# A macaron block on 8 cores: an end in 128-query tiles, float32 tiles on the diagonal, raw gate/up weights for the last FFN, and new step orders

## The chip, the cores and the metric

One Trainium2 chip, 8 cores, one program. Each core does its own share with no exchange: batch row core // 4, and of every group of 128 tokens its own 32 rows as queries. The time is device microseconds of the slowest core; lower is better. Names below: PE is TensorE, ACT ScalarE, DVE VectorE, POOL GpSimd, SP SyncE (it issues most DMAs).

## The reference

Input x is 2 x 1024 x 256, float32. Three residual steps:

```
x = x + 0.5 * ffn(layernorm(x))
x = x + attn(layernorm(x))        # 16 heads of 128, causal, ALiBi bias
x = x + 0.5 * ffn(layernorm(x))

ffn:  x = fwht(x * SU_ug) / 64
      h = silu(x @ W_gate.T * s_gate) * (x @ W_up.T * s_up)      # 1024 wide
      return fwht(h * SU_dp) / 64 @ W_down.T * s_dn
attn: softmax(clip(q k^T / sqrt(128)) + bias + causal) v, then Wo
```

LayerNorm has no affine part, eps is 1e-5; fwht is a normalized Walsh-Hadamard transform over the last axis.

## The kernel before

A core computes the first FFN and the second LayerNorm for all 1024 tokens of its row (G = 2 groups of 512), since every token is a key, and attention and the second FFN for its Q = 256 own queries. Precision is kept by splitting a float32 operand into a high float32r part (ACT copies and rounds) and a low part (DVE or POOL subtracts), and mm3 (L48 to L52) multiplies high by high, high by low, low by high: three float32r products on the lines L50, L51, L52. Every product that reads fresh data so has a chain behind it: PE into a PSUM bank, ACT's high copy, DVE's difference, PE again.

Attention works on keys and values without Wk and Wv: `a` items fold Wk into the query (q_abs), and the mix step multiplies probabilities with LayerNorm's output (value); `z` items apply Wv afterwards, and `out` applies Wo. The 16 heads go in QUADS = 4 quads of 4 heads, two pairs of heads each. In a quad a score unit u = quad * 8 + g takes 32 own rows of 4 heads (128 queries) of token group g against the g + 1 key tiles of 128 that are not masked; exp, the norm on POOL, turn (transposes of the probabilities into p_t) follow. Steps are:

- scores u, turn u, and mix (quad, half, c): half 0 takes query groups 0 to 3 with 4 key tiles, half 1 groups 4 to 7 with 8. The tiles near the diagonal have 512, 384, 256 and 128 columns; the last has 128. c is one of two halves of the 256 features.
- item z, out: Wv and Wo per pair of heads.
- then the third LayerNorm (residual, ln3_stats, rstd on POOL, ln3_apply, ln3_turn), had2, and per hidden block of 128: up_gate2 (gate and up, 256 columns), silu, hid, split, down2. keep_warm (L977) multiplies keys into a free bank, with no reader, in the waits between.

What each engine does next is written out by hand in five tables: PE_STEPS, ACT_STEPS, DVE_STEPS, POOL_STEPS, SP_STEPS. An engine runs its table in order and stops at a semaphore that isn't there yet, with all behind it. Weights come in a ring of RAW = 3 places, w_raw: SP loads number n + 3 once POOL's split of number n is done (load_weight, L715); ACT makes the high part (L1109), POOL the low one (L795). w_dn, the folded down weights (2 MB with both parts), is spilled to HBM early and reloaded into q_abs1's place as w_dn2 at SP's step exp 25, since q_abs takes its place between. LN1_PARTS has pairs of token tiles 0, 1 and a double part; ln1_turn and had1 exist per part.

## Time and profile before

| | us |
|---|---|
| three timed runs, median (lowest to highest) | 302.58 (301.28 to 303.12) |
| the profiled execution | 300.8 |
| its slowest core, first to last instruction | 299.0 |
| the other cores | 295.6 to 298.6 |
| PE busy | 282.0 (94%) |
| DVE, ACT, POOL busy | 186.5, 138.3, 90.2 |
| granted PE clock, mean of the slowest core | 0.989 |

PE's busy time holds the drain of pipelined products, so the distance from one product's start to the next is the better price of a product, and an idle time of PE in the profile is a little shorter than the gap between starts. A plain float32 product leaves two records in the trace, a transpose one. The kernel falls into the start (to 16 us), the first FFN (to about 102 us, with the first quad's first half laid between), attention (to 272) and the second FFN.

### The profile page before, as it was taken

Reading aid. Unit: us, or ns where it says so; the run is one execution under the profiler, and the core shown is the slowest. Engines: PE = TensorE matmul, PEld = TensorE weight load, DVE = VectorE, ACT = ScalarE, POOL = GpSimd, SP = SyncE. Lnnn points to the kernel's source line nnn. Section 1 sums busy time; section 2 is a strip of 40 time slices with the busy share of each in tenths; the row PEclk is TensorE's granted clock in tenths of the full one; section 3 lists DMA queues with packets and bytes.
Section 4 is the critical chain, followed back from the end, with each engine's and each line's share of the span. In section 5 each row is a group of like instructions: output and inputs, shape, how many; then the busy total and the mean of one; then the engine's idle time right before and its main releaser. Section 6 shows DMA issues by size and latency. Waiting matters only on the chain.

```text
span 299.0 us, 4778 instructions; the slowest of 8 cores (295.6 to 299.0 us)
## 1 busy us (share of the span) xinstructions
PE 282.0 (94%) x1783; PEld 251.7 (84%) x1783; DVE 186.5 (62%) x433; ACT 138.3 (46%) x282; POOL 90.2 (30%) x91
## 2 busy tenths in 40 slices
PE   6698999999999888998999999999998999999996
PEld 2596887998799878878889999899987989887995
DVE  2859977816746755978547769546764686326443
ACT  1364645420662354677444566236653365122341
POOL 1656002131012204585047632016473062001000
PEclk9699999999999999999999999999999999999999
DMA  6980000065200002223023210002392000000001
GB/s 165 319 283 8 2 0 0 3 200 232 79 0 2 4 16 71 52 68 93 2 71 97 82 36 2 0 0 47 107 297 79 0 1 3 2 0 0 2 0 35
DMA packets 7846, 18.40 MB, mean 62 GB/s; under 512 B 1040, under 2 KB 1808, under 8 KB 7440
## 3 DMA queue, kind: packets, MB, share of 16 engines
q1 hardware_dynamic: 7536, 17.96, 19.8%
q8 instruction: 14, 0.23, 0.3%
q10 hardware_dynamic: 288, 0.14, 0.2%
q14 instruction: 8, 0.07, 0.1%
HBM read 15.48 MB, written 2.36 MB: 60 GB/s over the span
## 4 chain that ended last, share of the span: by engine, by line
PE 79%; DVE 9%; DMA 4%; ACT 3%; issue 3%; POOL 1%; POOLq 0%; SPq 0%; ACTq 0%; DVEq 0%
PE bank L50 23%; PE bank L52 22%; PE bank L51 22%; PE bank L866 4%; PE bank L402 2%; DMA xs<-in_x 2%; DMA w_raw<-in_wo 2%; DVE y L327 1%; PE bank L990 1%; PE bank L919 1%; PE bank L340 1%; PE bank L908 1%; DVE bank L447 1%; DVE prob L1272 1%; DVE bank L1268 1%
## 5 line engine op out<-in xcount | busy, mean ns | idle before, releaser
L795 POOL TENSOR_TENSOR w_split<-w_raw,w_split 128x512 fp32r<-128x512 f32 x28 | 35.9, 1293 | 36.0 <-ACT w_split L1109 35.9
L801 POOL TENSOR_SCALAR prob<-prob,inv_sum 128x128 f32<-128x128 f32 (+7 forms) x32 | 24.2, 757 | 60.1 <-DVE inv_sum L1373 60.1
L50 PE MATMUL bank<-keys,q_abs 128*128 128x512 f32 (+3 forms) x96 | 34.6, 361 | 2.2 <-DVE minus_max L1272 1.3
L50 PE MATMUL bank<-ffn_y_t,w_ug 128*128 128x512 f32 (+1 forms) x100 | 35.6, 356 | 1.2 <-DVE keys L460 1.0
L1131 ACT ACTIVATE prob<-prob,minus_max 128x128 f32<-128x128 f32 (+7 forms) x32 | 24.8, 775 | 23.6 <-DVE minus_max L1272 23.4
L52 PE MATMUL bank<-ffn_y_t,w_ug 128*128 128x512 f32 (+1 forms) x100 | 35.0, 350 | 0.0
L51 PE MATMUL bank<-ffn_y_t,w_ug 128*128 128x512 f32 (+1 forms) x100 | 34.9, 349 | 0.0
L50 PE MATMUL bank<-p_t,value 128*128 128x512 f32 (+1 forms) x96 | 33.2, 346 | 0.9 <-DVE p_t L1284 0.8
L52 PE MATMUL bank<-p_t,value 128*128 128x512 f32 (+1 forms) x96 | 33.3, 347 | 0.0
L51 PE MATMUL bank<-p_t,value 128*128 128x512 f32 (+1 forms) x96 | 33.2, 345 | 0.0
L52 PE MATMUL bank<-keys,q_abs 128*128 128x512 f32 (+3 forms) x96 | 32.9, 342 | 0.0
L51 PE MATMUL bank<-keys,q_abs 128*128 128x512 f32 (+3 forms) x96 | 32.8, 342 | 0.0
L1284 DVE TENSOR_TENSOR p_t<-bank,p_t 128x512 fp32r<-128x512 f32 (+3 forms) x48 | 25.0, 551 | 11.1 <-ACT p_t L1144 10.8
L1292 DVE TENSOR_TENSOR mixed<-bank,mixed 128x512 fp32r<-128x512 f32 x16 | 11.1, 691 | 29.1 <-ACT mixed L1152 29.1
L1268 DVE TENSOR_SCALAR bank<-bank 128x512 f32<-128x512 f32 (+3 forms) x48 | 26.9, 560 | 3.6 <-PE bank L52 3.5
L1144 ACT ACTIVATE p_t<-bank 128x512 fp32r<-128x512 f32 (+3 forms) x48 | 21.4, 485 | 6.5 <-PE bank L866 6.5
L50 PEld LDWEIGHTS bank<-ffn_y_t,w_ug 128*128 128x128 f32 x100 | 19.0, 190 | 4.9 <-DVE keys L460 1.4
L1109 ACT ACTIVATE w_split<-w_raw 128x512 fp32r<-128x512 f32 x28 | 17.0, 625 | 11.5 <-PE bank L52 7.8
L447 DVE SCALAR_TENSOR_TENSOR bank<-bank,vec,ffn_silu 128x512 f32<-128x512 f32 (+1 forms) x24 | 16.0, 669 | 9.9 <-PE bank L52 7.4
L866 PE MATMUL bank<-mats,prob 128*128 128x128 f32 x144 | 21.0, 274 | 1.0 <-DVE p_t L1284 1.0
L50 PEld LDWEIGHTS bank<-keys,q_abs 128*128 128x128 f32 x96 | 18.1, 189 | 4.3 <-DVE minus_max L1272 1.6
L319 POOL TENSOR_TENSOR ln_rstd<-ln_var,minus_half 128x2 f32<-128x2 f32 (+1 forms) x10 | 7.2, 720 | 47.3 <-DVE ln_var L312 47.3
(136 smaller groups left out, 713.2 us busy)
## 6 DMA issues: line engine op xcount, KB each, us to landing
w_raw<-in_wv SPq DMA_DIRECT2D x8, 256.0 KB, 2.9
w_raw<-in_wo SPq DMA_DIRECT2D x8, 256.0 KB, 3.0
w_dn_spill<-q_abs SPq DMA_DIRECT2D x1, 2048.0 KB, 10.6
q_abs<-w_dn_spill SPq DMA_DIRECT2D x1, 2048.0 KB, 10.4
raw_ug<-in_ug SPq DMA_DIRECT2D x3, 512.0 KB, 10.9
w_raw<-in_wq SPq DMA_DIRECT2D x6, 256.0 KB, 3.2
w_raw<-in_wk SPq DMA_DIRECT2D x6, 256.0 KB, 2.7
raw_dn<-in_dn SPq DMA_DIRECT2D x1, 1024.0 KB, 13.2
```

Of the source, the lines that this page charges most:

```text
L50: nc.tensor.matmul(out, lhs[HI], rhs[HI], start=start, stop=False, **kw)
L51: nc.tensor.matmul(out, lhs[HI], rhs[LO], start=False, stop=False, **kw)
L52: return nc.tensor.matmul(out, lhs[LO], rhs[HI], start=False, stop=stop, **kw)
L447: self.nc.vector.scalar_tensor_tensor(ps, ps, self.vec[:, VEC_UP + j:VEC_UP + j + 1], self.silu[:, n % 2, :], ALU.mult, ALU.mult).then_inc ...
L795: nc.gpsimd.tensor_tensor(split(*a, LO), w_raw[:, n % RAW, :], split(*a, HI).bitcast(F32), ALU.subtract).then_inc(w_lo, 1)
L801: nc.gpsimd.tensor_scalar(row, row, inv_sum[:, u % KT:u % KT + 1], 1.0, ALU.mult, ALU.mult)\
L866: last = nc.tensor.transpose(turn_bank(k)[:, i * P:(i + 1) * P], prob[:, u % PROBS, t * P:(t + 1) * P], ident)
L1109: nc.scalar.activation(split(kind, pair, HI), w_raw[:, n % RAW, :], ACT.Copy).then_inc(w_hi, 1)
L1131: nc.scalar.activation(row, row, ACT.Exp, scale=-1.0, bias=minus_max[:, g:g + 1], accum_out=row_sum[:, g:g + 1]).then_inc(exp_done, 1)
L1144: nc.scalar.activation(turned_place(u, n, HI), turn_bank(k)[:, 0:cols] .rearrange("p (t q) -> p t q", q=P), ACT.Copy).then_inc(t_hi, 1)
L1268: nc.vector.tensor_scalar(ps, ps, CLIP, -CLIP, ALU.min, ALU.max).then_inc(clip_done, 1)
L1284: nc.vector.tensor_tensor(turned_place(u, n, LO), turn_bank(k)[:, 0:cols] .rearrange("p (t q) -> p t q", q=P), turned_place(u, n, HI).bitc ...
```

## The change

- Diagonal tiles: the last key tile of each mix step, 128 columns, is one float32 product of unsplit tiles (corner_v, corner_p) instead of a triple. The score of g = 0 is two float32 products (first_abs, first_keys) instead of two triples. ACT makes the unsplit copies, one more each; DVE and POOL split less.
- The last quad's mix result is kept unsplit (last_mixed), and z for its two pairs is computed in float32 from raw Wv (last_v), 128 queries at a time: last_z t, last_out t. The Wv weights of pairs 6 and 7 leave the weight ring.
- The third LayerNorm, Hadamard and the first EARLY = 4 gate/up blocks are done tile by tile in float32, on gate/up weights loaded a second time into prob's free places (raw_ug2). Blocks 4 to 7 run as before on 256 queries. The two tiles' results lie in banks 4 and 5.
- keep_warm goes. The start does ln1_turn 0, had1 0, ln1_turn 1, had1 1. All five tables have new orders. A scratch size for dynamic DMA is set to 4096.

```diff
 PE_STEPS = [
-    ("warm_up",), ("ln1_turn", 0), ("ln1_turn", 1), ("had1", 0), ("had1", 1), ("up_gate", 0, 0), ("up_gate", 0, 1),
+    ("warm_up",), ("ln1_turn", 0), ("had1", 0), ("ln1_turn", 1), ("had1", 1), ("up_gate", 0, 0), ("up_gate", 0, 1),
...
-    ("out", 4), ("turn", 29), ("mix", 3, 0, 0), ("out", 5), ("turn", 30), ("turn", 31), ("mix", 3, 0, 1),
-    ("mix", 3, 1, 0), ("mix", 3, 1, 1), ("item", "z", 3, 6, None), ("item", "z", 3, 7, None), ("out", 6), ("out", 7),
-    ("keep_warm", 5, 9), ("ln3_turn", 0), ("keep_warm", 5, 4), ("had2", 0), ("keep_warm", 5, 4), ("up_gate2", 0),
...
+    ("mix", 3, 0, 0), ("out", 4), ("turn", 29), ("out", 5), ("mix", 3, 0, 1), ("turn", 30), ("turn", 31),
+    ("last_z", 0), ("mix", 3, 1, 0), ("last_out", 0), ("mix", 3, 1, 1), ("ln3_turn", 0), ("last_z", 1), ("had2", 0),
+    ("up_gate2", 0), ("last_out", 1), ("up_gate2", 1), ("up_gate2", 2), ("down2", 0), ("ln3_turn", 1),
+    ("up_gate2", 3), ("had2", 1), ("down2", 1), ("down2", 2), ("up_gate2", 4), ("down2", 3), ("up_gate2", 5),
+    ("down2", 4), ("up_gate2", 6), ("down2", 5), ("up_gate2", 7), ("down2", 6), ("up_gate2", 8), ("up_gate2", 9),
+    ("down2", 7), ("up_gate2", 10), ("down2", 8), ("up_gate2", 11), ("down2", 9), ("down2", 10), ("down2", 11),
...
+EVENTS = [(j, t) for t in range(QT) for j in range(EARLY)] + [(j, None) for j in range(EARLY, JC)]
...
+    def pe_up_gate(self, pe, e, raw_block):
+        (j, t), width = EVENTS[e], self.width(e)
...
+                if t is not None:
+                    at = (c * 2 + s) * P
+                    last = self.nc.tensor.matmul(ps, raw_block(j)[:, at:at + P], self.y_raw[:, t, c, :],
+                                                 start=(c == 0), stop=(c == DC - 1))
...
+                elif kind == "exp" and a[0] == (QUADS - 1) * KT + 2:
+                    for pair in (PAIRS - 2, PAIRS - 1):
+                        sp.dma_start(last_v[:, pair % 2, :], w_views["v"][pair]).then_inc(last_v_in, 16)
+                elif kind == "turn" and a[0] in (UNITS - 3, UNITS - 2):
+                    row = a[0] - (UNITS - 3)
+                    sp.wait_ge(t_done, through(TURNS, lambda e: e[0] == a[0]))
+                    sp.dma_start(prob[:, a[0] % PROBS, :].rearrange("p (j n) -> p j n", j=2),
+                                 ug_v[:, 2 * row:2 * row + 2, :]).then_inc(raw_ug2_in[row], 16)
...
+                        if g == 0:
+                            last = nc.tensor.matmul(bank[m % 2][:, 0:P],
+                                                    first_abs[:, quad % 2, c, :, :].rearrange("p h r -> p (h r)"),
+                                                    first_keys[:, c, :], start=(c == 0), stop=(c == DC - 1))
...
+                    if t == tiles - 1:
+                        last = nc.tensor.matmul(bank[4 + c][:, 512 - P:512], corner_v[:, half, c * P:(c + 1) * P],
+                                                corner_p[:, half, :], start=False, stop=True)
...
+            def last_z(t):
+                pe.wait_ge(last_v_in, 32)
...
+                            last = nc.tensor.matmul(last_z_ps(t, pair % 2 * 2 + i).rearrange("p (g r) -> p g r", r=OWN),
+                                                    last_v[:, pair % 2, at:at + DH], rhs,
...
+                if quad == QUADS - 1:
+                    nc.scalar.activation(last_mixed[:, half, c, :], bank[4 + c], ACT.Copy).then_inc(raw_mixed, 1)
+                    return
...
+            def had2_copy(t):
+                act.wait_ge(had2_done, t + 1)
+                ps = had_out().rearrange("p (c q) -> p c q", c=DC)
+                nc.scalar.activation(y_raw2[:, t, :, :], ps, ACT.Copy).then_inc(y2_raw, 1)
+                act.wait_ge(s_done, len(PIECES))
+                nc.scalar.activation(y_t2[:, HI, :, t * P:(t + 1) * P], ps, ACT.Copy).then_inc(y2_hi, 1)
```

What the orders come to, at three places. PE at the start, before (own_x is the warm-up, mats,y are transposes, signed,had the Hadamard products):

```order
L975 MATMUL bank<-own_x 128x512 x3
L340 MATMUL bank<-mats,y 128x128 x8
L402 MATMUL bank<-signed,had 128x256 x16
L50 MATMUL bank<-ffn_y_t,w_ug 128x256
L51 MATMUL bank<-ffn_y_t,w_ug 128x256
```

and now:

```order
L1183 MATMUL bank<-own_x 128x512 x3
L348 MATMUL bank<-mats,y 128x128 x4
L410 MATMUL bank<-signed,had 128x256 x8
L348 MATMUL bank<-mats,y 128x128 x4
L410 MATMUL bank<-signed,had 128x256 x8
L52 MATMUL bank<-ffn_y_t,w_ug 128x256
L53 MATMUL bank<-ffn_y_t,w_ug 128x256
```

Half of the transposes and Hadamard products now stand ahead of the second half's. SP behind the loads of pair 4's weights (in_wv, in_wo are raw Wv and Wo; w_dn_spill is the reload), before:

```order
L719 DMA w_raw<-in_wv 128x512 [waits weight_lo]
L719 DMA w_raw<-in_wo 128x512 [waits weight_lo] x2
L756 DMA q_abs<-w_dn_spill 128x4096 [waits spilled,scores_done]
L719 DMA w_raw<-in_wo 128x512 [waits weight_lo]
L719 DMA w_raw<-in_wv 128x512 [waits weight_lo] x2
L760 DMA out<-out_sb 128x256 [waits y_out] x2
```

and now:

```order
L866 DMA w_raw<-in_wv 128x512 [waits weight_lo]
L866 DMA w_raw<-in_wo 128x512 [waits weight_lo] x4
L903 DMA q_abs<-w_dn_spill 128x4096 [waits spilled,scores_done]
L866 DMA w_raw<-in_wv 128x512 [waits weight_lo]
L907 DMA last_v<-in_wv 128x512 x2
L911 DMA prob<-in_ug 128x2x512 [waits turned_done] x2
L915 DMA out<-out_sb 128x256 [waits y_out] x2
```

Four loads of Wo stand together ahead of the reload, where one of them (Wo for pair 6) stood behind it, and two loads of Wv left the ring for last_v. PE from the last out product to the second FFN, before (keys is keep_warm):

```order
L52 MATMUL bank<-w_split,q_t 128x256
L981 MATMUL bank<-keys 128x512 x9
L340 MATMUL bank<-mats,y 128x128 x4
L981 MATMUL bank<-keys 128x512 x4
L402 MATMUL bank<-signed,had 128x256 x8
L981 MATMUL bank<-keys 128x512 x4
L50 MATMUL bank<-ffn_y_t,w_ug 128x256
```

and now, from the last product of mix 3,1,1 (a corner) to the first gate/up event (y_raw,prob) and the first product of last_out 1:

```order
L1043 MATMUL bank<-corner_p,corner_v 128x128
L1166 MATMUL bank<-mats,y 128x128 x2
L1139 MATMUL bank<-last_mixed,last_v 128x128 x8
L1174 MATMUL bank<-signed,mats 128x128 x3
L1174 MATMUL bank<-signed,minus_had 128x128
L518 MATMUL bank<-y_raw,prob 128x128 x4
L52 MATMUL bank<-w_split,q_abs 128x256
```

The filler is gone, and the z products of the second tile stand between the first tile's transposes and its Hadamard products.

## Rows read from the trace of the kernel before

**Rows 1.** The page, parts 1 and 2: busy time, and tenths in 40 slices.

```profile
PE 282.0 (94%) x1783; PEld 251.7 (84%) x1783; DVE 186.5 (62%) x433; ACT 138.3 (46%) x282; POOL 90.2 (30%) x91
...
PE   6698999999999888998999999999998999999996
...
PEclk9699999999999999999999999999999999999999
```

**Rows 2.** Waits of PE: who waited for whom; total us, times, longest.

```profile
PE bank L340 <- DVE y L327: 4.6, 4, 2.7
...
PE bank L50 <- DVE minus_max L1272: 1.3, 1, 1.3
...
PE bank L50 <- DVE q_abs L1246: 0.9, 1, 0.9
PE bank L50 <- DVE p_t L1284: 0.8, 1, 0.8
```

**Rows 3.** Timeline behind 267.8: start, us, engine, line, operation, shapes, count, idle before.

```profile
267.85 0.28 PE L52 MATMUL bank<-mixed,w_split 128*128 128x256 f32 x1
...
268.17 0.60 ACT L1124 ACTIVATE q_t<-bank 128x512 fp32r<-128x512 f32 x1
...
268.82 0.39 PE L50 MATMUL bank<-w_split,z_t 128*128 128x256 f32 x1 [0.69 <-DVE z_t L1246]
...
271.80 2.23 PE L981 MATMUL bank<-keys 128*128 128x512 f32 x9
...
272.57 0.42 DVE L1305 TENSOR_TENSOR own_x<-bank,own_x 128x256 f32<-128x256 f32 x1
...
275.11 0.44 PE L340 MATMUL bank<-mats,y 128*128 128x128 f32 x2 [0.36 <-DVE y L327]
...
276.52 1.23 PE L402 MATMUL bank<-signed,had 128*128 128x256 f32 x8
...
278.77 0.39 PE L50 MATMUL bank<-ffn_y_t,w_ug 128*128 128x256 f32 x1
...
295.86 0.28 PE L52 MATMUL bank<-q_abs,ffn_hid_t 128*128 128x256 f32 x1
```

**Rows 4.** Timeline of PE at 260, float32r products.

```profile
259.61 0.27 PE L51 MATMUL bank<-p_t,value 128*128 128x256 f32 x1
259.73 0.28 PE L52 MATMUL bank<-p_t,value 128*128 128x256 f32 x1
259.84 0.23 PE L50 MATMUL bank<-p_t,value 128*128 128x128 f32 x1
...
260.13 0.45 PE L50 MATMUL bank<-p_t,value 128*128 128x512 f32 x1
```

**Rows 5.** Timeline of PE at 82: float32 products, then float32r.

```profile
81.77 2.05 PE L919 MATMUL bank<-own_raw,first_w 128*128 128x128 f32 x16
83.58 0.37 PE L50 MATMUL bank<-q_abs,value 128*128 128x256 f32 x1
83.78 0.28 PE L51 MATMUL bank<-q_abs,value 128*128 128x256 f32 x1
```

**Rows 6.** Timeline from 226 to 229, ACT and PE.

```profile
226.47 0.63 ACT L1109 ACTIVATE w_split<-w_raw 128x512 fp32r<-128x512 f32 x1 [2.85 <-DMA w_raw<-in_wo]
227.01 0.26 ACT L1144 ACTIVATE p_t<-bank 128x128 fp32r<-128x128 f32 x1
...
228.99 0.39 PE L50 MATMUL bank<-keys,q_abs 128*128 128x256 f32 x1 [1.30 <-DVE minus_max L1272]
```

**Rows 7.** Timeline of the start, POOL, DVE and PE.

```profile
5.36 0.72 POOL L319 TENSOR_TENSOR ln_rstd<-ln_var,minus_half 128x2 f32<-128x2 f32 x1 [4.53 <-DVE ln_var L312]
...
8.21 0.73 DVE L327 TENSOR_SCALAR y<-xs,ln_mean_var,ln_rstd 128x256 f32<-128x256 f32 x2
...
12.15 3.76 PE L402 MATMUL bank<-signed,had 128*128 128x256 f32 x16
...
15.71 0.41 PE L50 MATMUL bank<-ffn_y_t,w_ug 128*128 128x256 f32 x1
```

More of the change, by code:

```diff
@@ new lines @@
+    ("down", 9, 1), ("down", 10, 1), ("turn", 1), ("down", 11, 1), ("down", 12, 1), ("turn", 2), ("down", 13, 1),
+    ("down", 14, 1), ("turn", 3), ("down", 15, 1), ("ln2_turn", 1), ("mix", 0, 0, 0), ("mix", 0, 0, 1),
+    ("ln2_turn", 2), ("item", "q", 0, 0, 1), ("item", "q", 0, 1, 1), ("item", "a", 0, 0, 1), ("item", "a", 0, 1, 1),
+    ("item", "a", 0, 2, 1), ("item", "a", 0, 3, 1), ("scores", 4), ("item", "q", 1, 2, None), ("scores", 5),
+    ("item", "a", 1, 4, None), ("item", "a", 1, 5, None), ("turn", 4), ("item", "q", 1, 3, None), ("scores", 6),
@@ L493, in build @@
         near_bias = sb("near_bias", [P, 2 * P])
+        corner_v, corner_p = sb("corner_v", [P, 2, D]), sb("corner_p", [P, 2, P])
+        last_v, minus_had = sb("last_v", [P, 2, 512]), sb("minus_had", [P, P])
+        first_keys, first_abs = sb("first_keys", [P, DC, P]), sb("first_abs", [P, 2, DC, QUAD, OWN])
         own_x = sb("own_x", [P, QT, D])
@@ new lines, in ln3_turn, with had2 @@
+            def ln3_turn(t):
+                pe.wait_ge(ln3.y_done, t + 1)
+                if t == 0:
+                    pe.wait_ge(last_z_lo, 1)
+                else:
+                    pe.wait_ge(y2_lo, t)
+                for c in range(DC):
+                    last = nc.tensor.transpose(turned3(t, c), y3[:, t, c * P:(c + 1) * P], ident)
+                last.then_inc(ln3.turned, 1)
+            def had2(t):
+                pe.wait_ge(minus_had_set, 1)
+                pe.wait_ge(signed2_done, t + 1)
+                for c, i in [(0, 0), (0, 1), (1, 0), (1, 1)]:
+                    last = nc.tensor.matmul(had_out(i), minus_had[:, :] if c and i else raw_had, signed2[:, t, c, :],
+                                            start=(c == 0 and i == 0), stop=(c == DC - 1), skip_group_check=True)
+                last.then_inc(had2_done, 1)
@@ L1013, in _ @@
                 elif kind == "had2":
-                    ffn2.pe_had(pe, 0, slice(0, Q), bank[6:8], had, signed2, ln3.lo_done, False)
+                    had2(*a)
+                elif kind == "last_z":
+                    last_z(*a)
+                elif kind == "last_out":
+                    last_out(*a)
                 elif kind == "ln2_turn":
@@ L1085, in own_raw_part @@
                                                 .rearrange("p (g r) -> p g r", r=OWN), own, ACT.Copy)
+                if part == 0:
+                    for c in range(DC):
+                        last = nc.scalar.activation(first_keys[:, c, :], bank[6 + c][:, 0:P], ACT.Copy)
                 last.then_inc(own_raw_done, 1)
@@ L1123, in item @@
                     return
+                if kind == "a" and part != 1:
+                    width = Q if part is None else Q // 2
+                    first = item_bank(kind, quad, ab, part)[:, 0:2 * width].rearrange("p (a q) -> p a q", a=2)
+                    nc.scalar.activation(first_abs[:, quad % 2, :, ab % QUAD, :], first[:, :, 0:OWN], ACT.Copy)
                 nc.scalar.activation(item_place(kind, quad, ab, part, HI),
```

500 lines of the change are left out of this document (322 added, 178 removed), and 10 rows, old and new, of tables (DVE_STEPS, PE_STEPS).

## The prediction

> **What bounds the kernel now.** I read the page first: TensorE (PE) is busy for 282.0 of 299.0 us, its digits fall below 9 only in slices 1, 2, 4, 14 to 16, 19, 31 and 40 (7.5 us each), and its granted clock stands at full speed in every slice but the second [rows 1]. The reader is to see a kernel in which nothing but PE's queue matters: a change pays only if PE issues less work or waits less. So I went next to the list of who waited for whom on PE. Outside the start (4.6 us for y) its waits are few and short: 1.3 us for minus_max, 0.9 us for q_abs and 0.8 us for p_t are among the longest [rows 2]. That list leaves out the 17 keep_warm products (L981), which are counted as busy. The timeline of the end shows them: the last out product is issued by 271.80, and the first gate/up product of the second FFN starts at 278.77 [rows 3]. Of these 6.97 us only four transposes and eight had products (L402), some 1.4 us, are work. The chain there is serial: residual, statistics, transpose, sign, Hadamard, split.
>
> All sums below go against the profiled execution: its slowest core spans 299.0 us and it took 300.8; the three timed runs have the median 302.58, so I subtract the same amount from 302.58.
>
> **Prices.** A float32r product costs its distance to the next start: 0.12 us for 256 columns, and a whole triple of 128 columns takes 0.29 us (259.84 to 260.13) [rows 4]; three times half of 0.12 would be 0.18, so small products do not shrink in proportion. A plain float32 product of 128 columns leaves two records: 16 records of L919, 8 products, run from 81.77 to 83.58, and the first float32r product behind them takes 0.20 instead of 0.12, together 1.89 us or 0.23 each [rows 5]. So one float32 product is 0.06 cheaper than a triple at 128 columns, but two of them (0.46) are dearer than one triple at 256 columns (0.36).
>
> The Trainium skill (FP8 and Floating Point Precision, section TensorE Precision Notes) says that true FP32 takes four passes through the array. Read as four passes against the three of a split, each diagonal tile would get a third dearer, not cheaper: an estimate by it is 0.39 against 0.29, so 16 corners would cost 1.6 us where my sum below saves 1.0. The row for L919 agrees with four passes of 128 columns, but the row for the triple shows what the rule alone does not tell of this kernel, that three passes of 128 columns already cost 0.29.
>
> **1. Diagonal tiles (corner_p, corner_v) and first score (first_abs, first_keys).** Sixteen mix steps each exchange a triple for one float32 product: 16 x 0.06 = -1.0 us. Four scores with g = 0 exchange two triples (0.58) for two products (0.46): -0.5 us. ScalarE (ACT) pays with some 27 small copies, at 0.26 us as the 128x128 p_t row [rows 6], 7 us in all. ACT is 46% busy [rows 1] and most copies lie beside saturated PE work; I cost them at nothing, and keep up to 2 us of them for places where items and scores follow each other closely.
>
> **2. Weight ring.** Before, SyncE issues the 2 MB reload of w_dn2 ahead of the load of Wo for pair 6. ACT then sits 2.85 us until that load lands, turn 24's p_t copy stands behind it, VectorE's (DVE's) biasing behind that, and PE waits 1.30 at 228.99 [rows 6]. After it four Wo loads are out before the reload, two Wv splits (ACT, POOL and their ring places) are gone, and ACT's split of Wo 5 stands behind turn 23. What follows on ACT are rows that already hold their data. I take the whole wait back: -1.4 us with the longer distance between starts. The two last_v loads and the two half-megabyte raw_ug2 loads are queued behind the reload or turn 29 and 30, more than 15 us ahead of their users. If the reload were still in front, the 1.4 us stays.
>
> **3. Other step orders.** ln2_turn 1, four transposes of 0.11, moves into the 0.8 us wait for p_t ahead of the first mix [rows 2]: -0.4. Behind it the wait for own_raw only shifts. The waits in slices 14 to 19, of which q_abs with 0.9 is one [rows 2], hang on the chains item, copy, difference, whose lengths do not change; turn 4 later on DVE and scores 8 earlier might fill up to 1 us, and the added copies might cost as much: 0, with 1.5 us either way.
>
> **4. Start.** rstd of the first pair is ready at 6.08, but its apply waits until 8.21 behind the second pair's statistics [rows 7]. With consts ahead, which waits for two small loads whose landing no row here shows, apply 0 starts between 6.1 and 8.2; I take it 0.5 us earlier and had1 0 fills PE's wait for y. But pair 1's statistics, hence POOL's rstd, fall behind apply 0 by about 1 us, and PE runs had1 1 before its first gate/up product. Of 16 L402 products that stand between 12.15 and 15.71 [rows 7], eight move ahead of ln1_turn 1; the second pair is 1 to 1.3 us later. Net -0.4 us, between -1.3 and +0.8.
>
> **5. The end.** Work added: the z products of the last quad go from 24 of 256 columns (2.9 us) to 16 float32 (3.7): +0.8. Hadamard, 8 of 256 to 8 float32 (1.0 to 1.8): +0.9. Gate/up blocks 0 to 3, 48 of 256 to 32 float32 (5.7 to 7.4): +1.7. Together +3.4 us; projection and down products are the same in number.
> Waits removed: the 5.6 us of filler and waiting between 271.80 and 278.77, the 0.7 us for z_t (0.85 between starts) [rows 3], and, as an estimate, 0.2 before the third mix: -6.7.
> Waits that come instead, walked through in PE's new order:
> - mix 3,1,0 needs turn 31 split. ACT now takes the last_mixed copy and one corner copy first (0.60 and 0.26); last_z 0 (1.8 us) covers most: 0.7 left.
> - tile 0: last_out 0, then mix 3,1,1 (4.7 us) covers residual, statistics, rstd and apply; the same chain took from 272.57 to 275.11, 2.5 us [rows 3]. No wait. ACT's table load lies under mix 3,1,0.
> - up_gate2 0 directly behind had2 0: drain 0.3 (267.85 to ACT at 268.17), one 256-column copy 0.4: 0.75. The same before up_gate2 4, where only down2 1 and 2 cover: 0.6.
> - ln3_turn 1 behind last_out 1: 2.5 us of chain against up_gate2 1, 2 and down2 0 (2.2 us): 0.5, and its hid chain, which stands behind this apply on DVE, delays up_gate2 3 by 0.25.
> - the last down2 has two down2 steps (1.4 us) ahead of it instead of three: 0.25.
> Sum 3.05. End: 3.4 - 6.7 + 3.05 = -0.25 us. So much of the old wait is bought back with dearer products that I expect the headline part to bring almost nothing by itself.
>
> **Sum.** -1.5 (1) -1.4 (2) -0.4 (3) -0.4 (4) -0.25 (5) = -3.95, call it -4.0 us: 302.6 - 4.0 = 298.6 us, 1.3% faster.
>
> **Rivals.**
> *A, waits move, time stays.* ACT's 7 us of new copies land between items and scores, the start loses what it won, the end keeps 2 us more of waits than I count. For it: PE waited there already. Against: in slices 20 to 30 PE stays at 9 [rows 1]. Each of the three is worth 1 to 2 us; two of them leave 298.6 + 3 = 301.6, within 1%. Here belongs also the price of float32: at a third over a triple, the corners lose 16 x 0.16 = 2.6 us against my sum and the four first scores, at 0.78 instead of 0.46 each, 1.3 us: 302.5. Chance of all this 28%, of which the dearer price, against the row, 4%. (It is the rule of the Trainium skill named above, as read there.)
> *B, more waits go than I count.* The waits of slices 14 to 19 (four of them at digit 8, each short of 0.75 to 1.5 us, some 3.5 us together) largely vanish and tile 1's chains hide better: 298.6 - 3.5 = 295. For it: all five step tables changed. Against: the chains there are through ACT and DVE, which get no less work. Chance 20%.
> *C, slower: the clock.* keep_warm is gone, and the end is now small products with waits in between. At the start the engine had run three warm-up products and then idled, and its clock fell to half (0.6 in the second slice) [rows 1]; the 16 L402 products then took 3.6 us from 12.15 to 15.71 [rows 7], 0.22 each, waits included, instead of 0.12. If the end drops to half clock, every us of it that the lower clock rules loses about 0.45 us. It decides against the change once some 16 us of the end run at 1.2 GHz: 7 us lost, 298.6 + 7.2 = 305.8. Against: the waits that I find are under 1 us each, and PE kept full clock through 1.3 us at 229 and through slices 14 to 19. Chance 6%; a short drop (3 us lost) falls into A.
>
> **How the numbers follow.** Forecast (gain of 1% to 2%, near 298.6) 46%, B 20%, A 28%, C 6%. About 1% is what a measurement of this kernel can tell from no change; the limit is 299.6. The forecast's own range, 297 to 300, puts about 6 of its 46 above 299.6: faster 0.60 (40 + 20), same 0.33, slower 0.07. The range from 294.5 to 302.5 leaves out C and the far ends of A and B, 2 in 10.
>
> **What would show it.** Right: two-record products at 0.11 a record for corner_p; no ACT wait for w_raw near 226 and no PE wait over 0.5 us near 229; first gate/up product of the first FFN between 14.5 and 15.6; PE waits in the end for y_raw (two of about 0.7), y (0.5) and p_t (0.7), about 3 us with the small ones; clock full from the third slice on; the end from the first transpose of turn 30 to the last down product, which starts at 295.86 before [rows 3], about a quarter us shorter once mix 3,0,1 is counted to both. Wrong: a wait of over 1 us for prob (raw_ug2 late), a wait for last_v, a clock below 1 after 250, new waits in slices 20 to 29, or a mix whose last float32 product takes over 0.3 us.

## The result, and the profile after

The changed kernel took 298.2 us (median of four runs, 297.1 to 298.6) beside 301.9 (four runs, 301.1 to 303.1) of the kernel before, a ratio of 0.988 [0.984, 0.992]. A second set gave 298.1 beside 300.4, a ratio of 0.991 [0.988, 0.994]. The brackets are 95% intervals. Executions in which one die ran clearly longer than the other at a lower clock are left out of all times and ratios. The forecast was 298.6 us, 1.3% faster. The time held; the terms under it did not all hold, and that they came out at the forecast together is luck. Most of what follows is about that.

The page of the changed kernel, parts 1 and 2 (slowest core, 296.3 us), against [rows 1]:

```profile
span 296.3 us, 4826 instructions; the slowest of 8 cores (291.9 to 296.3 us)
...
PE 283.2 (96%) x1774; PEld 254.3 (86%) x1774; DVE 181.7 (61%) x434; ACT 142.1 (48%) x320; POOL 85.8 (29%) x90
...
PE   6699999999999998979999999999999999999996
...
PEclk9668999999999999988999999999999999999999
```

TensorE (PE) is busy 1.2 us longer in a span 2.7 us shorter. Busy time includes stretches at a lower clock: the PEclk digits are low in slices 2, 3 and 4, where before only slice 2 was, and lower again in slices 18 and 19 (126 to 141 us), where before there was full clock. The digits 8 of before in slices 4, 14, 15, 19 and 31 have gone; slice 18 has a new 7.

PE's waits, against [rows 2]:

```profile
PE bank L348 <- DVE y L335: 1.8, 1, 1.8
PE bank L410 <- DVE signed L368: 1.8, 2, 1.1
...
PE bank L1031 <- DVE p_t L1529: 1.2, 1, 1.2
PE bank L52 <- DVE q_abs L1491: 0.9, 1, 0.9
PE bank L518 <- ACT y_raw L1386: 0.7, 2, 0.5
...
PE bank L1008 <- DVE minus_max L1517: 0.3, 1, 0.3
```

The 1.3 us for minus_max near 229 is gone, as forecast, and so is a wait of 1.0 us for keys at 29.71, which the prediction did not name. In the kernel before it was:

```profile
29.71 0.50 PE L50 MATMUL bank<-ffn_y_t,w_ug 128*128 128x512 f32 x1 [1.00 <-DVE keys L460]
```

A wait for p_t of 1.2 us, before the transposes of turn 5, is the longest one behind the start.

The end of the changed kernel, PE's timeline (float32r products left out), against [rows 3]:

```profile
266.99 1.95 PE L1139 MATMUL bank<-last_mixed,last_v 128*128 128x128 f32 x16
268.78 0.83 PE L1174 MATMUL bank<-signed,mats 128*128 128x128 f32 x6
269.45 0.39 PE L1174 MATMUL bank<-signed,minus_had 128*128 128x128 f32 x2
270.31 1.16 PE L518 MATMUL bank<-y_raw,prob 128*128 128x128 f32 x8 [0.47 <-ACT y_raw L1386]
...
275.37 0.44 PE L1166 MATMUL bank<-mats,y 128*128 128x128 f32 x2 [0.33 <-DVE y L335]
...
278.86 1.16 PE L518 MATMUL bank<-y_raw,prob 128*128 128x128 f32 x8 [0.27 <-ACT y_raw L1386]
```

Between starts the waits are 0.64 at 270.31, 0.49 at 275.37 and 0.43 at 278.86. With 0.34 for p_t at 256, 0.31 before had2 of tile 1 and 0.19 before the last down product, that makes 2.4 us, where step 5 wrote 3.05. The clock is full there (1.00 from 250 to 296). Sixteen records of z products (L1139) take 1.79 us to the next start, 0.22 a product.

The start, PE's timeline, against [rows 7]:

```profile
8.39 0.63 PE L348 MATMUL bank<-mats,y 128*128 128x128 f32 x4 [1.79 <-DVE y L335]
10.13 2.05 PE L410 MATMUL bank<-signed,had 128*128 128x256 f32 x8 [1.11 <-DVE signed L368]
12.30 1.12 PE L348 MATMUL bank<-mats,y 128*128 128x128 f32 x4
14.07 2.08 PE L410 MATMUL bank<-signed,had 128*128 128x256 f32 x8 [0.66 <-DVE signed L368]
15.95 0.41 PE L52 MATMUL bank<-ffn_y_t,w_ug 128*128 128x256 f32 x1
...
20.50 0.40 PE L52 MATMUL bank<-ffn_y_t,w_ug 128*128 128x512 f32 x1
```

The first gate/up product comes at 15.95 (15.71 before), and behind it the 256-column products stand 0.21 apart instead of 0.12 until 19.79. The first 512-column product is at 20.50; in the profile of before it was at 18.75.

Windows of the changed kernel (columns: us, busy time of PE, PEld, DVE, ACT, POOL, then the granted clock, DMA share, GB/s):

```profile
10.00:19.00 9.00, 8.09 (x35) 7.43 (x36) 4.81 (x9) 3.38 (x7) 5.30 (x6) 0.50 1.00 323
...
132.50:135.50 3.00, 3.00 (x16) 3.00 (x15) 1.69 (x6) 1.71 (x5) 2.39 (x3) 0.50 0.21 75
136.00:140.00 4.00, 3.97 (x35) 3.79 (x34) 3.06 (x8) 3.68 (x10) 2.11 (x3) 1.00 0.44 131
```

The granted clock is at its lower level (0.50, 1.2 GHz) for 10.2 us from 9.5 in this core, where before it was 6.8 us, and again for 3.4 us from 132.4.

Since the cores start at different times, I compare stretches between products that both kernels have, each the median of 8 cores, in us:

| | to first 512-column product | from it to first fold | to first keys by w_split | to first mixed by w_split | to last product |
|---|---|---|---|---|---|
| before | 18.05 | 32.62 | 64.36 | 42.18 | 137.19 |
| changed (second profile) | 19.07 | 31.24 | 63.86 | 41.88 | 134.09 |
| changed, start order of before | 16.75 | 31.25 | 63.87 | 41.89 | 134.10 |
| changed, diagonal split again | 19.23 | 31.25 | 64.28 | 42.20 | 135.95 |
| before, reload later | 16.75 | 32.62 | 64.35 | 42.18 | 136.33 |
| before, statistics 3 earlier | 17.45 | 31.96 | 64.34 | 42.17 | 137.06 |
| before, new start order | 18.56 | 32.62 | 64.33 | 42.18 | 137.01 |
| changed, start filled | 17.12 | 31.23 | 63.87 | 41.88 | 134.09 |
| changed, start and scores 8 filled | 17.20 | 31.24 | 63.86 | 41.85 | 134.08 |

The first fold is the first Hadamard product on q_abs; "by w_split" marks the first product of that tile with w_split. All columns but the first repeat within some 0.1 us from core to core, with these exceptions: the fourth is 1.2 to 1.5 us longer in cores whose clock drops near 130, the last one differs by 1.1 us between the cores of the kernel before (by up to 1.6 in the runs with its end order), and single cores were once 0.7 and 1.0 us longer in the fourth and the second. The row of the second profile is used, since in the first one all cores had a granted clock of 0.81 from about 23 us on, for 15 us on one die and 6 on the other, which no other profile showed.

### The profile page after: what moved, and what is told of

Same layout as the page of the kernel before. It is cut to its first block, busy times and chain, and to the rows that moved or that the text cites. A ratio compares the mean times of both kernels' runs of the same rounds, so it can differ in the third digit from the quotient of the medians.

```text
span 296.3 us, 4826 instructions; the slowest of 8 cores (291.9 to 296.3 us)
## 1 busy us (share of the span) xinstructions
PE 283.2 (96%) x1774; PEld 254.3 (86%) x1774; DVE 181.7 (61%) x434; ACT 142.1 (48%) x320; POOL 85.8 (29%) x90
## 4 chain that ended last, share of the span: by engine, by line
PE 84%; DVE 6%; issue 5%; ACT 2%; DMA 2%; POOLq 0%; POOL 0%; ACTq 0%; DVEq 0%
PE bank L52 24%; PE bank L53 23%; PE bank L54 23%; PE bank L1031 5%; DMA mats<-in_c_mats 2%; PE bank L410 1%; PE bank L1088 1%; PE bank L518 1%; PE bank L1192 1%; DVE p_t L1529 1%; PE bank L1077 1%; PE bank L1043 1%; DVE y L335 1%; PE bank L348 1%; DVE prob L1517 0%
## 5 line engine op out<-in xcount | busy, mean ns | idle before, releaser
L953 POOL TENSOR_TENSOR w_split<-w_raw,w_split 128x512 fp32r<-128x512 f32 x26 | 33.4, 1289 | 36.0 <-ACT w_split L1320 36.0
L52 PE MATMUL bank<-keys,q_abs 128*128 128x512 f32 (+2 forms) x88 | 32.4, 368 | 0.9 <-DVE q_abs L1491 0.9
L54 PE MATMUL bank<-keys,q_abs 128*128 128x512 f32 (+2 forms) x88 | 30.8, 350 | 0.0
L1529 DVE TENSOR_TENSOR p_t<-bank,p_t 128x384 fp32r<-128x384 f32 (+3 forms) x48 | 24.0, 530 | 11.0 <-ACT p_t L1361 10.8
L53 PE MATMUL bank<-keys,q_abs 128*128 128x512 f32 (+2 forms) x88 | 30.7, 349 | 0.0
L52 PE MATMUL bank<-p_t,value 128*128 128x512 f32 (+2 forms) x80 | 29.7, 371 | 0.4 <-DVE p_t L1529 0.4
L54 PE MATMUL bank<-p_t,value 128*128 128x512 f32 (+2 forms) x80 | 28.9, 361 | 0.0
L53 PE MATMUL bank<-p_t,value 128*128 128x512 f32 (+2 forms) x80 | 28.8, 360 | 0.0
L52 PE MATMUL bank<-ffn_y_t,w_ug 128*128 128x512 f32 (+1 forms) x68 | 27.2, 400 | 0.0
L53 PE MATMUL bank<-ffn_y_t,w_ug 128*128 128x512 f32 (+1 forms) x68 | 27.0, 398 | 0.0
L54 PE MATMUL bank<-ffn_y_t,w_ug 128*128 128x512 f32 (+1 forms) x68 | 27.0, 397 | 0.0
L1361 ACT ACTIVATE p_t<-bank 128x384 fp32r<-128x384 f32 (+3 forms) x48 | 21.1, 469 | 4.5 <-PE bank L1031 4.5
L1320 ACT ACTIVATE w_split<-w_raw 128x512 fp32r<-128x512 f32 x26 | 15.8, 628 | 8.6 <-PE bank L54 7.8
L52 PEld LDWEIGHTS bank<-keys,q_abs 128*128 128x128 f32 x88 | 16.7, 189 | 2.5 <-DVE q_abs L1491 1.1
L1031 PEld LDWEIGHTS bank<-mats,prob 128*128 128x128 f32 x144 | 16.8, 143 | 2.1 <-issue 1.4
L54 PEld LDWEIGHTS bank<-keys,q_abs 128*128 128x128 f32 x88 | 16.7, 189 | 1.8
L52 PEld LDWEIGHTS bank<-p_t,value 128*128 128x128 f32 x80 | 15.1, 188 | 3.5 <-issue 1.1
```

The source lines that it names most:

```text
L52: nc.tensor.matmul(out, lhs[HI], rhs[HI], start=start, stop=False, **kw)
L53: nc.tensor.matmul(out, lhs[HI], rhs[LO], start=False, stop=False, **kw)
L54: return nc.tensor.matmul(out, lhs[LO], rhs[HI], start=False, stop=stop, **kw)
L953: nc.gpsimd.tensor_tensor(split(*a, LO), w_raw[:, n % RAW, :], split(*a, HI).bitcast(F32), ALU.subtract).then_inc(w_lo, 1)
L1031: last = nc.tensor.transpose(turn_bank(k)[:, i * P:(i + 1) * P], prob[:, u % PROBS, t * P:(t + 1) * P], ident)
L1320: nc.scalar.activation(split(kind, pair, HI), w_raw[:, n % RAW, :], ACT.Copy).then_inc(w_hi, 1)
```

## The experiments

Twelve runs follow; they were taken in three sets of four, each set on another chip. Ratios are to the kernel before, in the same set. Where two changed kernels of different sets are compared, it is by these ratios. In the edits, ... stands for lines left out, and table lines are shown in part.

**The changed kernel again**, with no edit.

> The changed kernel as it is, to be measured beside the runs below. Both theories: 0.988 of before, some 298 us. Theory K (clock): in half or more of the cores the half clock at the start lasts 6.8 to 10.2 us, and the first 512-column product starts at 18 to 20.5 us, later than the 16 to 19 of before. Theory O (order): it is later in all cores whatever the clock.

Ratio 0.991 [0.988, 0.994]. The half clock of the start lasted 10.2 us in three cores, 6.8 in three, 3.4 in two, and the latter two reached the first 512-column product at 16.8 and 17.4, the others at 17.7 to 20.5: later with the clock (theory K), and not in all cores alike. The drop near 130 was there in cores 2, 3 and 4, and their fourth stretch was 43.4 us beside 41.85 in the others.

**The changed kernel with the start order of before.**

```diff
-    ("warm_up",), ("ln1_turn", 0), ("had1", 0), ("ln1_turn", 1), ("had1", 1),
+    ("warm_up",), ("ln1_turn", 0), ("ln1_turn", 1), ("had1", 0), ("had1", 1),
-    ("zeros",), ("ln1_stats", 0), ("consts",), ("ln1_apply", 0), ("ln1_stats", 1), ("ln1_turn", 0), ("ln1_apply", 1),
+    ("zeros",), ("ln1_stats", 0), ("ln1_stats", 1), ("ln1_apply", 0), ("consts",), ("ln1_apply", 1), ("ln1_turn", 0),
```

(and ACT's table as PE's.)

> The changed kernel with the start order of before on PE, ACT and DVE (both LN1 pairs' statistics, both transposes, then both Hadamards). Theory K: PE has 16 Hadamard products in one piece ahead of the first gate/up product, so the clock comes back after 3.4 or 6.8 us and not after 10.2; the first 512-column product starts about 1 us earlier in the median core, and the kernel is 0.5 to 1 us faster than a_again (0.985 of before). Rival (my prediction's step 4): the new start order saves 0.4 us, so this kernel is 0.4 us slower than a_again.

295.2 us, ratio 0.981 [0.978, 0.984], 2.9 us faster than the changed kernel in the same set. The first 512-column product comes at 16.75 instead of 19.07, and no core is at half clock for more than 6.8 us in the start. The new start order costs 1%, three times and more what theory K gave it, and is the one part of the change that loses. The slowest core of a_again is both a late one in the start (20.46) and one that drops near 130; the slowest of this profile comes to the same product at 18.57.

**The kernel before with only the new start order** (the same edit the other way).

> The kernel before with nothing but the new start order. Theory K: 0.5 to 1 us slower than before (ratio 1.002 to 1.004), first 512-column product about 1 us later in the median core. Rival (step 4 of the prediction): 0.4 us faster.

Ratio 1.006 [1.002, 1.009], 1.8 us slower, where theory K said 0.5 to 1. Core 4 shows the same picture as the changed kernel:

```profile
8.57 0.63 PE L340 MATMUL bank<-mats,y 128*128 128x128 f32 x4 [2.17 <-DVE y L327]
10.31 2.05 PE L402 MATMUL bank<-signed,had 128*128 128x256 f32 x8 [1.11 <-DVE signed L360]
12.48 1.11 PE L340 MATMUL bank<-mats,y 128*128 128x128 f32 x4
14.25 2.08 PE L402 MATMUL bank<-signed,had 128*128 128x256 f32 x8 [0.66 <-DVE signed L360]
16.12 0.41 PE L50 MATMUL bank<-ffn_y_t,w_ug 128*128 128x256 f32 x1
```

Four cores had 10.2 us of half clock and reached the first 512-column product at 19.7 to 20.7; three cores had none and reached it at 16.0 to 16.6. The four are those whose first transposes start at 8.3 to 8.6, the three start them at 6.7 to 7.3. In the kernel before, six cores that start them at 7.7 to 9.1 had 6.8 us of half clock, the other two 3.4, and none more. So the order alone brings the long low stretch, but only in the cores that start their transposes late; why they do (when their input lands) is not traced here.

**The changed kernel with its start filled.** Reader-less products of zeros (into a free bank, with a result that nothing uses) stand in the waits, and WARM_UP is 4 instead of 3.

```diff
-    ("warm_up",), ("ln1_turn", 0), ("had1", 0), ("ln1_turn", 1), ("had1", 1),
+    ("warm_up",), ("ln1_turn", 0), ("fill", 1, 1), ("had1", 0), ("fill", 1, 1), ("ln1_turn", 1), ("fill", 3, 1), ("had1", 1),
+                for _ in range(products):
+                    nc.tensor.matmul(bank[b], zeros[:, 0:P], zeros, start=True, stop=True)
```

> The changed kernel with four warm-up products instead of three and three products without a reader laid into PE's waits between ln1_turn 0, had1 0, ln1_turn 1 and had1 1. Theory K: the half clock at the start shrinks to 3.4 us or vanishes in most cores, the first 512-column product starts near 16.4 us in them, and the kernel is 1 to 2 us faster than a_again. Rival: the start is bound by the chain through DVE and POOL, the fillers change the clock but not the time, or delay the chain by their own 0.9 us each.

Ratio 0.981 [0.978, 0.985], 3.1 us faster than the changed kernel. The order is the changed one, only the fillers are added, and no core was at half clock in the start; the latest core reaches the first 512-column product at 18.1 instead of 20.5. That shows the clock, not the order of the work, to be what the new start loses by.

**Diagonal tiles and first scores split again** in the changed kernel (the four edits to PE, ACT, POOL and DVE undone), here PE's:

```diff
-                    if t == tiles - 1:
-                        last = nc.tensor.matmul(bank[4 + c][:, 512 - P:512], corner_v[:, half, c * P:(c + 1) * P],
-                                                corner_p[:, half, :], start=False, stop=True)
-                        continue
```

> The changed kernel with its diagonal tiles and first scores split again: triples of float32r in place of the plain float32 products, and without the extra copies on ScalarE. Theory (step 1 of the prediction): 16 corners lose 0.07 each (0.29 to 0.30 a triple against 0.22) = 1.1 us, four first scores get two triples of 0.29 for two products of 0.22 to 0.23 = 0.5, so 1.6 us slower, 299.7 against 298.1. Rival, the four-pass reading (a plain product costs a third more than its triple): this kernel would be 2.6 + 1.3 = 3.9 us faster, 294.2. Second rival, the copies: ScalarE's 7 us of extra copies cost as much as the products save: within 0.5 us of 298.1. In the profile, a corner triple should stand 0.29 to 0.30 from the next start.

Ratio 0.998 [0.996, 1.001], so 0.7% slower than the second set of the changed kernel and 1.0% slower than the first: 2 to 3 us. The stretches of the table add to 0.42 + 0.32 + 1.86 = 2.6 us, all of them behind the first score, and that is the better figure for step 1. PE's timeline there:

```profile
262.78 0.22 PE L52 MATMUL bank<-p_t,value 128*128 128x128 f32 x1
262.83 0.28 PE L53 MATMUL bank<-p_t,value 128*128 128x128 f32 x1
262.95 0.28 PE L54 MATMUL bank<-p_t,value 128*128 128x128 f32 x1
263.06 0.33 PE L52 MATMUL bank<-w_split,q_abs 128*128 128x256 f32 x1
263.23 0.27 PE L53 MATMUL bank<-w_split,q_abs 128*128 128x256 f32 x1
```

The triple takes 0.28 and the product behind it 0.17, together 0.45. The same place in the changed kernel:

```profile
260.53 0.38 PE L1043 MATMUL bank<-corner_p,corner_v 128*128 128x128 f32 x2
260.67 0.36 PE L52 MATMUL bank<-w_split,q_abs 128*128 128x256 f32 x1
260.87 0.28 PE L53 MATMUL bank<-w_split,q_abs 128*128 128x256 f32 x1
```

It takes 0.14 and 0.20, together 0.34, and so it is at the seven corners that a float32r product follows: 0.11 to 0.12 saved. At the other nine, which stand before transposes or another float32 product, the corner takes 0.22, and the saving is about 0.08. A first score takes 0.36 and then 0.21 where the split one takes 0.62 and 0.17: 0.22 saved and up to 0.3 in quads 2 and 3, while the one of quad 1 lies in a wait. By these starts the corners save 1.5 us where the prediction had 1.0, and three first scores 0.8 where it had 0.5 for four. That is 2.3 of the 2.6 us; the rest I did not take apart. The copies on ACT cost nothing that shows.

**The changed kernel without tile-wise gate/up blocks** (EARLY = 0, 8 blocks of 256 queries, z, Hadamard and out still by tiles).

```diff
-EARLY = 4
+EARLY = 0
-    ("up_gate2", 0), ("last_out", 1), ("up_gate2", 1), ("up_gate2", 2), ("down2", 0), ("ln3_turn", 1),
-    ("up_gate2", 3), ("had2", 1), ("down2", 1), ("down2", 2), ("up_gate2", 4), ("down2", 3), ("up_gate2", 5),
...
+    ("last_out", 1), ("ln3_turn", 1), ("had2", 1), ("up_gate2", 0), ("up_gate2", 1), ("up_gate2", 2), ("up_gate2", 3),
...
```

> The changed kernel with no tile-wise gate/up blocks: all 8 hidden blocks of the second FFN on split operands and 256 queries, while float32 z, Hadamard and the two out steps by tile stay. By the prices of step 5 its gate/up work is 1.7 us less (48 products of 256 columns at 0.12 for 32 float32 at 0.23). Theory A (the raw blocks hide the chain of tile 1): it waits behind last_out 1 for ln3 of tile 1 (2.5 us), then for sign, Hadamard, high copy and difference (2.3 us), with nothing to lie under; some 4 us more of waits than the changed kernel, so 2 to 3 us slower: 300.5. Rival B (the dearer products buy back what the waits cost): within 0.7 us of 298.1. Rival C: the longer waits drop the granted clock to half for the blocks behind them, and it ends 5 us or more slower, 303 or above.

Ratio 1.006 [1.003, 1.008], slower than the kernel before, and 4.3 to 5.2 us slower than the changed one by the two ratios of that. The last stretch is 4.4 us longer (138.47). PE's timeline behind the last out product, core 0:

```profile
272.95 0.44 PE L1164 MATMUL bank<-mats,y 128*128 128x128 f32 x2 [2.47 <-DVE y L333]
274.20 1.62 PE L1172 MATMUL bank<-signed,mats 128*128 128x128 f32 x6 [0.81 <-ACT signed L1414]
...
277.45 0.58 PE L52 MATMUL bank<-q_abs,w_ug 128*128 128x256 f32 x1 [1.21 <-DVE q_abs L1593]
```

Waits of 2.47, 0.81 and 1.21 us, and behind them 6.8 us at half clock in every core. The waits of theory A and the clock of rival C both came, and the size lies between theirs (2 to 3, and 5 or more). By step 5's prices the gate/up blocks are 1.7 us cheaper here; the waits and the clock take that back and 4.4 more.

**The kernel before without keep_warm.**

```diff
-    ("keep_warm", 5, 9), ("ln3_turn", 0), ("keep_warm", 5, 4), ("had2", 0), ("keep_warm", 5, 4), ("up_gate2", 0),
+    ("ln3_turn", 0), ("had2", 0), ("up_gate2", 0),
```

> The kernel before with its 17 keep_warm products taken out and nothing else. Theory: the wait behind the last out product is then 5.6 us of nearly bare idle time in three pieces, and the granted clock drops to half for the Hadamard products and the first hidden blocks: at 10 us of half clock some 4.5 us slower than the kernel before, 305.5. Rival: short products between the waits are enough and the clock stays: within 0.5 us of 301.0. If the clock drops here, the changed kernel keeps it because its end waits are under 0.8 us each; if it doesn't, the removal of keep_warm was free in any order.

Ratio 1.008 [1.006, 1.011], 2.5 us slower. Every core fell to half clock for 6.8 or 10.2 us from 271 to 276 on:

```profile
273.46 0.41 PE L340 MATMUL bank<-mats,y 128*128 128x128 f32 x2 [2.37 <-DVE y L327]
...
275.65 1.50 PE L402 MATMUL bank<-signed,had 128*128 128x256 f32 x8 [0.98 <-DVE signed L360]
278.09 0.58 PE L50 MATMUL bank<-ffn_y_t,w_ug 128*128 128x256 f32 x1 [0.93 <-DVE ffn_y_t L416]
```

The expectation had the clock right and its price too high (4.5 us). The last stretch is 2.5 us longer too (139.69). keep_warm was doing work. The two ends that drop, this one and the one without tile-wise blocks, both have an idle wait over 2 us and others near 1; the changed kernel, at full clock without keep_warm, has none over 0.5 us.

**The kernel before with the reload of w_dn2 two exp steps later.**

```diff
-                elif kind == "exp" and a[0] == (QUADS - 1) * KT + 1:
+                elif kind == "exp" and a[0] == (QUADS - 1) * KT + 3:
```

> The kernel before with one edit: the reload of the folded down weights is issued two exp steps later, behind the weight loads of the ring. Theory (step 2): the reload in front of the load of Wo for pair 6 is the cause of ScalarE's 2.85 us and of TensorE's 1.30 at 228.99; both go, 1.4 us faster than the kernel before, 299.6 against 301.0, with no TensorE wait over 0.5 us near 229. Rival: ScalarE stands there for the order alone, and the load is only what came last: TensorE still waits 1 us or more near 229 and the time is within 0.4 us of the kernel before.

Ratio 0.998 [0.995, 1.001]: not told from no change by its time. The trace is clearer. In its slowest core ACT's wait is 0.71 us instead of 2.85:

```profile
225.01 0.63 ACT L1109 ACTIVATE w_split<-w_raw 128x512 fp32r<-128x512 f32 x1 [0.71 <-DMA w_raw<-in_wo]
```

PE's wait there is gone in seven of eight cores (0.26 us in the eighth), and the median last stretch falls from 137.19 to 136.33. The cause is as step 2 had it; its size is 0.9 us in the median core. In the profile of the kernel before, PE's wait near 229 is 1.30 us in core 0, which the prediction was read from, but nothing to 1.0 us in the other seven, and core 0's last stretch lies 1.6 above 136.33.

**The kernel before with statistics 3 one step earlier on DVE.**

```diff
-("hid", 1), ("hid_lo", 1), ("ln1_stats", 3), ("hid", 2),
+("hid", 1), ("ln1_stats", 3), ("hid_lo", 1), ("hid", 2),
```

> The kernel before with one swap in VectorE's table: statistics 3 ahead of the second difference of the first FFN (hid_lo 1) instead of behind it. Theory: TensorE's stall of 1.16 us at 29.71 (it waits for the difference behind the four applies of pair 2 and 3) goes with this swap alone, since VectorE then fills its 0.66 us wait for ScalarE's copy with the statistics; the stretch from the first 512-column gate/up product to the first fold product falls from 32.6 to 31.3 us, and the kernel is 1.3 us faster, a ratio of 0.996. Rival: the swap moves the applies by only 0.6 us, and the rest of the stall comes from other moves (the start, POOL's order): 32.0 us in that stretch, a ratio of 0.998 or above.

Ratio 0.998 [0.996, 1.000], 0.6 us. The stretch to the first fold went from 32.62 to 31.96, half of the way to 31.24. The stall is still there, shorter:

```profile
29.75 0.50 PE L50 MATMUL bank<-ffn_y_t,w_ug 128*128 128x512 f32 x1 [0.35 <-DVE keys L460]
```

The rival was the nearer one. The other 0.7 us come from moves around it that I did not take apart; the start order, which the rival names too, is not among them, since the stretch stays at 32.62 with the new order in the kernel before and at 31.25 with the old one in the changed kernel.

**Fillers around scores 8**, in the changed kernel with the start order of before: three 512-column products of keys ahead of it, five behind.

```diff
-    ("scores", 7), ("scores", 8), ("turn", 5),
+    ("scores", 7), ("keep_warm", 7, 3), ("scores", 8), ("keep_warm", 7, 5), ("turn", 5),
```

> The changed kernel with the start order of before and, new, eight reader-less products of keys of 512 columns in bank 7 in the two waits around scores 8 (three ahead of it, five behind it). Theory: the half clock at 126 to 134 that 3 of 8 cores showed comes from these waits; with them filled no core shows it, the stretch from quad 0's first key by w_split product to the first mixed one is 41.85 us in all cores (43.2 where it drops now), and since only the slowest cores count the kernel gains 0.5 to 1.4 us on the one with the start order alone: ratio 0.978 against 0.981. Rival: the eight products (1.9 us) are not covered, the stretch is 42.5 or more in every core and the ratio 0.982 or above.

```profile
127.78 0.84 PE L1187 MATMUL bank<-keys 128*128 128x512 f32 x3
128.57 0.68 PE L1008 MATMUL bank<-first_keys,first_abs 128*128 128x128 f32 x4
129.01 1.41 PE L1187 MATMUL bank<-keys 128*128 128x512 f32 x5
130.58 0.85 PE L1031 MATMUL bank<-mats,prob 128*128 128x128 f32 x6 [0.16 <-DVE p_t L1542]
```

No core's clock dropped there, and the fourth stretch is 41.8 to 41.9 in all eight cores. The fillers are hidden: 0.16 us of wait is left behind them. In the six profiles of kernels with the changed order and these waits unfilled, 15 of 48 cores dropped; in this one and the next two, none of 24. So the waits around scores 8 cause the drop. Yet the ratio, 0.982 [0.981, 0.984], is no better than the 0.981 without them. In this profile the slowest cores are the ones whose start was at half clock for 6.8 us; whether the two sets differ by enough to hide a gain of up to 1 us stays open.

**Both filled, with the start order of before, and with the changed one.** WARM_UP 4, three start fillers and the eight around scores 8.

> As the one before (start order of before, eight products around scores 8), and the start filled too: WARM_UP 4 and three reader-less float32 products between the transposes and the Hadamard products. Theory: no core shows half clock in the start, the 16 Hadamard products take 2.0 us instead of 3.1 to 3.6, and the first 512-column product starts at a median of 15.8 us instead of 16.8: ratio 0.975. Rival: each filler is 0.9 us and stands ahead of a product that is already due, so what the clock gives back is spent: median 16.8, ratio 0.978.

> The changed kernel with its own new start order, start fillers (WARM_UP 4, three float32 products) and the eight products around scores 8. Against the one before it tells the two start orders apart with the clock held at full speed. Theory: with the clock held the new order is worth nothing, as the second pair's statistics are the last to come in either order: within 0.5 us of the one with the old order and fillers. Rival: Hadamard of pair 0 under the wait for pair 1 gives 1 us: ratio 0.003 lower than with the old order.

Ratios 0.979 [0.977, 0.980] and 0.978 [0.977, 0.980]: 294.0 and 293.8 us beside 300.5. The two start orders are the same once the clock is held, as the theory for the second said. For the first the rival was the nearer one: the theory had a median of 15.8 and a ratio of 0.975. Against the run before, with only scores 8 filled, the first 512-column product is no earlier in the median (17.15 and 17.20 beside 17.27), but its latest core comes at 18.1 and 17.6 instead of 19.0, and the slowest core is what the metric counts. The spans of the better one lie between these two:

```profile
core 0: 291.7 us, clock 0.998
...
core 3: 290.2 us, clock 0.998
```

They lie within 1.5 us, those of the changed kernel within 4.4. The second of the two differs from the kernel with its start filled only by the fillers around scores 8: 0.978 beside 0.981, some 0.9 us, with intervals that overlap. This version is 1.3% faster than the changed kernel by the second set's ratio and 2.2% faster than the kernel before.

## Why the prediction was right, and where it was not

The sum said -3.95 us, and the two sets say -3.6 and -2.7 by their ratios. The step that failed is step 4, the start: it was to gain 0.4 us and costs 1.8 to 2.9. The terms:

| step | predicted | measured | from |
|---|---|---|---|
| 1, diagonal tiles and first scores | -1.5 | -2.6 | split again, sum of three stretches |
| 2, weight ring | -1.4 | -0.9 | reload later, last stretch |
| 3, other orders | -0.4 | -1.4 to the first fold, about 0 behind it | the table |
| 4, start | -0.4 (-1.3 to +0.8) | +1.8 to +2.9 | the two start runs |
| 5, end | -0.25 | about -0.4 | last stretch less 1 and 2 |

They add to -3.5 or -2.4. The total came out near the forecast because steps 1 and 3 gave some 2 us more, step 2 gave 0.5 less, and step 4 took 1.8 to 2.9 us where it was to give 0.4. These errors have nothing to do with each other, so the near total is luck and does not confirm the sum.

**Step 1** had the mechanism and a size too small. I priced the triple by its distance to the next start and the float32 product by a long row of them [rows 4, 5], and left out the product behind each. A float32 product that float32r products follow takes 0.34 with the product behind it, a triple 0.45. The four-pass estimate, by which undoing this part would have made the kernel 3.9 us faster, falls: it became 2 to 3 us slower. What the Trainium skill (FP8 and Floating Point Precision, TensorE Precision Notes) counts is passes, and the trace prices a single 128-column float32 product below three float32r ones.

**Step 2** had cause and place right: no ACT wait for w_raw near 226, no PE wait over 0.5 near 229. The size was one core's. PE's wait there differed from nothing to 1.3 us from core to core, and the profile shown was of the core with the longest.

**Step 3** failed in what it looked at, and its -0.4 that came out as -1.4 is no success either. It named the waits in slices 14 to 19 and the 0.8 us for p_t, and those together gave nothing: the third stretch is 0.50 shorter, of which the diagonal has 0.42, and the fourth 0.30, of which it has 0.32. The stall at 29.71, 1.16 us between starts, lay outside, although slice 4's digit was on the page [rows 1]. With what stands around it, it is 1.4 us (32.62 to 31.24 to the first fold) and the largest piece that no step has. One swap on DVE is half of it.

**Step 4** has the wrong sign, and it is the step that failed in its reasoning. It counted which products stand ahead of which and how late the second pair would be, at the durations of [rows 7], and put the price of the clock at nothing: it took the half clock of the start as fixed. In the new order PE's work comes in four short pieces, with a wait of 1.8 us ahead of the first and waits of 1.1 and 0.7 us between them, and the clock stays at 1.2 GHz through all four and into the gate/up products, 10.2 us instead of 6.8. Behind 15.95 some 18 products cost 0.21 instead of 0.12. With that clock held at full speed by fillers, the new order and the old one take the same time (0.978 and 0.979). The check it proposed (first gate/up product between 14.5 and 15.6) also missed, at 15.95 in the slowest core, though the median core had 14.85; but the loss is mostly behind that product, and the check did not look there.

**Step 5** held: -0.25 against about -0.4. Of its waits, y_raw (0.64 and 0.43 for 0.75 and 0.6), y (0.49 for 0.5) and the last down2 (0.19 for 0.25) came where they were put; p_t was 0.34 for 0.7, and the 0.31 before had2 of tile 1 was not foreseen. With 2.4 us of waits instead of 3.05 the step's own sum would be -0.9, so 0.5 us of the end stays without an account. The reason given for the small net gain holds: the dearer products buy back most of the old wait. But what they buy can be seen only against the right alternative. Without them the end is 4.4 us longer.

**The clock**, "full from the third slice on", was wrong twice. The third slice is at 0.6 and the fourth at 0.8 (the latter in this profile alone), and near 130 up to three of eight cores drop again. Rival C had looked for the drop in the end, where keep_warm had gone; there it didn't come: its waits are under 0.5 us, and the two ends that dropped had idle waits of over 2. It came where the prediction saw only an order of steps with waits that "might fill up to 1 us". That drop cost 1.2 to 1.5 us in a core. In the profiles of the changed kernel the slowest core was one that had it, yet taking it away alone left the ratio where it was (0.982 beside 0.981, from two sets); and with the start filled it is 0.978 beside 0.981. What it is worth by itself, from nothing to about 1 us, stays open within their intervals.

## What to carry to other kernels

When a change moves small work around waits, read the granted clock of the stretch first and price what follows at either level: an order that is as good or better by counting can lose 1% by keeping PE at 1.2 GHz. Reader-less products in those waits cost nothing that showed here where they end before what PE waits for (0.16 us of wait was left around scores 8), and on 8 cores they paid mostly by bringing the late cores in. Price a product together with the one behind it, and take a stall's size from all cores, not from the slowest one alone.

## What was not expected of the hardware

- Whether a core drops near 130 differs between cores of one execution with the same waits: 1 to 3 of 8 cores in each of six profiles of kernels with the changed order. In the second profile of the changed kernel, core 1, which kept full clock, and then core 2, which fell to 1.2 GHz at 131.7:

```profile
129.18 0.68 PE L1008 MATMUL bank<-first_keys,first_abs 128*128 128x128 f32 x4 [0.63 <-DVE minus_max L1517]
131.18 0.84 PE L1031 MATMUL bank<-mats,prob 128*128 128x128 f32 x6 [1.33 <-DVE p_t L1529]
```

```profile
129.81 0.68 PE L1008 MATMUL bank<-first_keys,first_abs 128*128 128x128 f32 x4 [0.61 <-DVE minus_max L1517]
131.82 1.51 PE L1031 MATMUL bank<-mats,prob 128*128 128x128 f32 x6 [1.32 <-DVE p_t L1529]
```

  What decides it is open. The kernel before has a wait of 1.0 us for p_t there, and no profile of a kernel with its order dropped.
- A float32 product of 128 columns with a float32r product behind it lets that one start after 0.13 to 0.14 us, though a row of them stands 0.22 apart.
